# First table's stage of a graph network: third term in the turn of its first difference, first term ahead of the copy of nodes

**Profile.** How to read it: one execution, slowest core, us unless ns; L and a number is a source line. 1 busy time by engine, 2 the same in 40 slices (tenths; PEclk the granted TensorE clock), 3 DMA queues, 4 the chain that set the end, 5 groups by cost and what they waited for, 6 DMA issues and landing times. The chain is left out here.

```text
span 4211.0 us, 66536 instructions
## 1 busy us (share of the span) xinstructions
PE 3110.6 (74%) x21940; PEld 2118.2 (50%) x22049; DVE 2310.9 (55%) x7491; ACT 1204.5 (29%) x2766; POOL 2843.2 (68%) x2851
## 2 busy tenths in 40 slices
PE   2677787878877888845444549877889878886886
PEld 1566665667655455423322235545555545554444
DVE  5677787879745666666667752243233432334223
ACT  1333333444523444344322330003111211112112
POOL 2777777777726767557747757746777577775775
PEclk8899999999988999975555569998999999998998
DMA  5324345555744444213444568746888578886876
GB/s 182 88 69 98 83 92 108 106 110 115 129 135 125 115 119 118 64 49 81 81 93 87 105 165 272 240 144 213 266 263 264 179 262 264 265 259 204 253 236 185
DMA packets 445630, 661.86 MB, mean 157 GB/s; under 512 B 64779, under 2 KB 310322, under 8 KB 444390
## 3 DMA queue, kind: packets, MB, share of 16 engines
q1 hardware_dynamic: 331494, 379.85, 32.9%
q0 software_dynamic: 113792, 277.69, 24.2%
HBM read 545.20 MB, written 112.09 MB: 156 GB/s over the span
## 5 line engine op out<-in xcount | busy, mean ns | idle before, releaser
L1742 POOL DMA_INDIRECT pass_rows<-table_sage,src_idx x1136 | 1086.6, 957 | 363.2 <-issue 340.1
L1164 POOL DMA_INDIRECT pass_rows<-table_tensor,src_idx x784 | 806.0, 1028 | 253.1 <-issue 234.8
L1801 PE MATMUL pass_dense_ps<-x 128*128 128x512 f16 x2352 | 544.9, 384 | 28.4 <-DMA x<-table_sage 28.3
L2727 POOL DMA_INDIRECT sort_rows<-table_sort,slot_idx x392 | 397.5, 1014 | 169.7 <-issue 116.1
L1397 POOL DMA_INDIRECT pass_rows<-table_gate,src_idx x338 | 335.1, 991 | 167.4 <-issue 97.2
L1801 PE MATMUL pass_dense_ps<-rb 128*128 128x512 f16 x2058 | 426.6, 362 | 22.7 <-DMA rb<-table_sage 21.0
L1247 PE MATMUL pass_sums_ps<-pass_hot,pass_prod_a 128*128 128x128 f32 x1568 | 231.4, 294 | 207.5 <-DVE ra L1264 176.3
L1872 DVE TENSOR_TENSOR pass_scaled_sums<-pass_sums_ps,rc 128x54 f32<-128x54 f32 (+18 forms) x340 | 60.9, 220 | 553.1 <-PE pass_sums_ps L1835 515.1
L1801 PEld LDWEIGHTS pass_dense_ps<-x 128*128 128x128 bf16 x2352 | 220.5, 99 | 275.3 <-DMA x<-table_sage 30.1
L1247 PEld LDWEIGHTS pass_sums_ps<-pass_hot,pass_prod_a 128*128 128x128 f32 x1568 | 204.5, 202 | 256.4 <-DVE ra L1264 198.4
L1835 PE MATMUL pass_sums_ps<-pass_hot,pass_rows 128*128 128x68 bf16 (+18 forms) x5472 | 214.3, 193 | 160.1 <-DMA pass_rows<-table_sage,src_idx 146.0
(11 more groups left out here) (386 smaller groups left out, 6219.4 us busy)
## 6 DMA issues: line engine op xcount, KB each, us to landing
rb<-dense SPq DMA_DIRECT2D x98, 512.0 KB
x<-dense SPq DMA_DIRECT2D x196, 256.0 KB
x<-table_sage SPq DMA_DIRECT2D x196, 192.0 KB
rb<-dense SPq DMA_DIRECT2D x98, 296.0 KB
dense<-re SPq DMA_DIRECT2D x9, 3136.0 KB, 24.3
pass_counts<-dense SPq DMA_DIRECT2D x98, 256.0 KB
rb<-table_sage SPq DMA_DIRECT2D x196, 96.0 KB
table_sage<-x SPq DMA_DIRECT2D x24, 768.0 KB
```

The source lines that it names most:

```text
L1164: nc.gpsimd.indirect_dma_start(rows[:, h, t, :], None, table, bass.IndirectOffsetOnAxis(ap=idx[:, at:at + 1], axis=0)).then_inc(gathered[h ...
L1742: nc.gpsimd.indirect_dma_start(rows[:, h, t, :], None, table, bass.IndirectOffsetOnAxis(ap=idx[:, at:at + 1], axis=0)).then_inc(gathered[h ...
L1801: ins = nc.tensor.matmul(dense_ps[:, a * most_cols + at:a * most_cols + to], table_ring[:, k, from_table:from_table + P], counts_ring[:, k ...
L2727: nc.gpsimd.indirect_dma_start(rows[:, b, j, :], None, table, bass.IndirectOffsetOnAxis(ap=slot_idx[:, at:at + 1], axis=0)).then_inc(gathe ...
```

**Old kernel.**

- median of 3 runs: 4216.73 us (4206.05 to 4224.12)
- the profiled execution's own time: 4212.96 us
- its span in the profile: 4211.0 us
- PE busy: 3110.6 us (74%)
- POOL busy: 2843.2 us (68%)
- DVE busy: 2310.9 us (55%)
- ACT busy: 1204.5 us (29%)
- stage at issue: first ACT instruction to last third term: 52.38 to 112.16 us of the span
- first gather of the pass that follows: 114.94 us

**Computes.**

```python
s_in, s_hid = 1 / sqrt(N_BASIS), 1 / sqrt(N_HID)
y0, y1 = _fctp(x0, x1, node_attr, W_l10, W_l11)          # the table: attr * (x @ W)
h = silu(edge_length_embedded @ W_fc1 * s_in)            # 100000 edges x 10 inputs
w = h @ W_fc2 * s_hid
x0s, x1s = y0[edge_src], y1[edge_src]                    # gathered from the table
```

**Change tried.** ACT's loop makes the first term of piece i ahead of its copy of chunk i, where the copy came first. DVE's loop goes first difference of piece i, evacuation of chunk i, third term of piece i, where it went evacuation of chunk i, first difference of piece i, third term of piece i - 1. The loop is one turn shorter. PE, POOL and SyncE keep their programs.

```diff
             for i in range(max(count, SPLIT)):
+                if i < SPLIT:
+                    first_term(i)
                 if i < count:
                     if i >= 2:
                         act.wait_ge(flipped, i - 1)
                     nc.scalar.activation(stage[:, i % 2, :], X[:, i * W:(i + 1) * W], ACT.Identity).then_inc(staged, 1)
-                if i < SPLIT:
-                    first_term(i)
...
-            for i in range(max(count, SPLIT + 1)):
+            for i in range(max(count, SPLIT)):
+                if i < SPLIT:
+                    take_first(i)
                 if i < count:
                     evacuate(i)
                 if i < SPLIT:
-                    take_first(i)
-                if 0 <= i - 1 < SPLIT:
-                    third_term(i - 1)
+                    third_term(i)
```

**Effect.** The edit hardly moved the run time (-0.23%).

| | before | after |
|---|---|---|
| median | 4217.42 us (22 runs) | 4207.84 us (22 runs) |
| ratio after / before | | 0.9977, 95% interval 0.9967 to 0.9987 |
| profiled execution's own time, span | 4212.96, 4211.0 us | 4203.84, 4201.9 us |
| stage: first ACT instruction to end of the last third term | 52.38 to 112.17 us: 59.8 | 51.95 to 101.40 us: 49.4 |
| first gather of the next pass | 114.94 us | 104.16 us |

The account below looks back on a forecast made before the run. The bound was the two-buffer ring in the first table's stage, about 60 of 4211 us. Five steps at 1.7 to 2.1 us less plus some 2 give 10 to 12: 4216.7 - 11 = 4206 us, range 4192 to 4218.

Parts of the forecast that it names:

- one store would stand in series for every two pieces: First table's stage: the store is paid once per two pieces, together 12.3 us, or 6.1 a piece.
- the steps on the engines: Per two pieces: ACT 1.03, copy about 0.95, PE 3.32, evacuation 1.09, third term 1.18 us, besides the store.
- The sum of 10 to 12 us: Total gain in the first table's stage: five steps at 1.7 to 2.1 us less, plus some 2 us.
- some 2 us at the start: Extra gain at the start of the first table's stage, beside the five steps between first terms.
- ACT's copy and PE would come onto the path: In the stage, copy (about 0.95 us) and PE's seven blocks (3.32) join the path, taking back part of the gain.
- The store at 4.7 us: In the first table's stage, a store of terms takes 4.7 us from issue to the first term it releases.
- The way to a loss: Two stores share the DMA engines, landing after 8.5 to 9 us: 17 against 16.3, about 4219; no separate chance.
- POOL's cast: In the first table's stage, the cast takes 1.90 us and, after the change, hides beside PE.
- What follows: The edge pass after the first table's stage starts as much earlier, and nothing in it changes.
- the ring: First table's stage: two buffers that pieces of edge inputs go round; a store's landing lets the next first term start.

**Why the prediction was right.**

The forecast was 4206 us, 0.26% less, in a range of 4192 to 4218; measured were 4207.84 us, 0.23% less by the medians and 0.13 to 0.33% by the interval. The main cause of the 9.6 us is the third term of a piece, made in the same turn as its first difference. The three terms of a piece lie in one of two buffers, and a buffer can take the next piece only when its store has landed. Before, DVE made a piece's third term behind the next piece's first difference, and that one waited for the store of the piece two before it; so every piece went through one whole store and three short steps in series, and the first terms stood 7.7 us apart on average. With the third term alone moved, the stage went from 59.8 to 43.5 us and the kernel from 4216.6 to 4201.8 us. With only ACT's order changed (a piece's first term ahead of the copy of a chunk of nodes), the stage went to 86.8 us and the kernel to 4247.6 us.

The steps, one by one:

- That one store would stand in series for every two pieces and no longer for every one, which gives 6.1 us a piece and 1.7 to 2.1 less than before: it was 6.0 on average between the first terms of pieces 2 and 7 (65.72 to 95.60 us, five turns; before 68.03 to 106.73, 7.7 each). In the two pieces from 78.56 to 90.67 us the steps on the engines took 7.7 us, where their sum was forecast at 7.6, and the store 4.45, where 4.7 was put.
- The sum of 10 to 12 us, from five shorter turns and some 2 us at the start: the turns gave 8.8, the earlier start of piece 2's first term, counted from ACT's first instruction, 1.9, and the last piece took 0.4 longer from the start of its first term to the end of its third (5.80 against 5.44), since DVE still had piece 6 to finish: 10.3 in the stage. The prediction gave no working for the 2 us. The traces have it: piece 0's store was issued 8.8 us after ACT's first instruction and not 11.2, and took 0.5 us longer.
- That ACT's copy and PE would come onto the path and take part of the gain back: they did, and took nearly half of it. With DVE's loop changed and ACT's order left as it was, the stage took 40.9 us and the kernel 4196.9 us; with ACT's order changed as well, the stage took 49.4 and 49.5 us in two executions and the kernel 4207.8 and 4208.1 us. ACT's new order costs 8.5 us in the stage, nearly as much as the whole change brings.
- The store at 4.7 us from issue to the first term that it lets go: by the landing times the median of the eight stores was 4.2 us before and 4.3 after, but the longest rose from 4.7 to 7.3 us, where a second store, a table store and loads of input were under way. The way to a loss, that every store would land after 8.5 to 9 us, did not come. It was also added up wrong: with the 7.6 us of steps such a store gives 16.1 to 16.6 us for two pieces, not 17, which against 16.3 is still no gain. The shortest store in the traces took 3.8 us before and after, and 3.7 with ACT's order alone changed. The Trainium skill, page "SBUF — State Buffer", section "The DMA setup-cost knee", fits a transfer alone as 2 us plus its bytes over 436 GB/s. For 742.5 KB that is an estimate of 3.7 us by that page, and the shortest stores agree.
- POOL's cast, which makes the second term, at 1.90 us was mis-sized: it took 1.01 after the change. It had no weight in the sum, as it hides under PE. With DVE's loop alone changed, 1.90 us had been put between first difference and third term; the cast took 1.01 there, and DVE's evacuation of 1.09 us ran beside it. That is one reason why the turns came out at 4.7 us on average and not 4.9.
- That what follows, the pass over the edges and the rest, moves along and changes nothing: in two executions of the changed kernel the first gather came 10.8 and 10.4 us earlier, the last gather of the first pass 4.3 and 9.2, and the span ended 9.1 and 12.6 us earlier; the medians say 9.6 and 8.5. That the measured 9.6 us came this close to the forecast 11 is in part luck: the interval reaches from 5 to 14 us, and the second set of times gave 8.5.

Not tried: a third buffer for the terms, which would loosen the ring itself.

**What to carry to other kernels.**

When two buffers go round through a store, write down the chain from the store's landing to the next store of the same buffer, with each engine's own order in it: work of another piece that stands ahead on an in-order engine belongs to the chain, and one subtraction a turn too late cost 16 us of the stage here. Hide a helper's latency with work whose input is already there: the evacuation did that as long as its copy had been made a turn earlier, and became a wait of 3.2 us for PE once the copy stood behind the same store. Try the halves of such a change apart, as one may pay for the other: with DVE's loop alone changed the kernel took 4196.9 us, with ACT's order changed too 4207.8 and 4208.1.

**What the runs showed of the hardware.**

POOL's cast of 128x990 f32 to bf16 took 1.90 us where DVE's third term (two inputs in SBUF) had started 0.15 us ahead of it, and 1.01 us beside the evacuation (one input in PSUM) or an idle DVE; the third term took 1.18 us either way, and POOL's memset 1.43 us even beside it. A cast in the kernel before and one in the kernel after:

```profile
78.46 1.90 POOL L333 CAST re<-rc 128x990 bf16<-128x990 f32 x1 [4.84 <-DVE rc L380]
```

```profile
80.88 1.01 POOL L333 CAST re<-rc 128x990 bf16<-128x990 f32 x1 [3.97 <-DVE rc L380]
```

The third term beside the first of them runs from 78.31 to 79.49 us, so the two ran together for 1.03 us, and the cast took 0.89 us more than alone: it nearly stood still beside the third term. The Trainium skill, page "SBUF — State Buffer", section "Who interferes with whom", says that a DVE instruction with two SBUF inputs contends with a GpSimd instruction that reads SBUF and not with one that only writes it. The traces agree, with the three durations above.

A chunk's rows on PE took 3.33 us where the granted clock was 0.50 (1.2 GHz) and 1.80 us where it was 1.00 (2.4 GHz). In the kernel after, PE had idled 1.7 to 7.4 us before each chunk from the third on, and four of those five ran wholly at the lower level, the last at 0.56. The idle just before a chunk does not settle it: behind 1.70 us of idle the chunk at 85.61 us ran at 0.50, and in the kernel with DVE's loop alone changed the chunk at 77.27 us ran at 1.00 behind 1.66. With the copy behind the first term these 1.5 us stand in the ring. In the second execution of the changed kernel one chunk ran at 0.76 and took 2.25 us, and that piece's store was issued 1.1 us sooner after its first term (6.60 against 7.66 us in the first execution). With DVE's loop alone changed PE is off the ring. The Trainium skill, page "TensorE: Matmul & The Clock Gate", section "What's actually happening", names 1.2 GHz as the clock of an idle or cold array. The chunk at 80.57 us, behind 3.68 us of idle, agrees.
